# Output projection's stage of an attention + FFN kernel: x loaded ahead into places of its own, the variance of x1 on ScalarE, V's weights requested first

## What was changed

- x of all 16 tiles is fetched again by POOL: tiles 0 to 3 into the old four places, 4 to 7 into the second half of the transposed-x buffer, 8 to 15 into the part of V's buffer that the first gate and up outputs don't use. Tiles 0 to 7 are requested in the last pair of heads, 8 and 9 after attention, 10 to 15 one at each of `lnx(4)` to `lnx(9)`. x1 is made in the same place and isn't overwritten by another x; only tiles 4 to 15 are stored to HBM and read again at the end, 0 to 3 stay.
- DVE no longer takes statistics of x1. The mean of x1 follows from the means of x and of the shifted z; ACT gets a new event `sq(j)`, a Square over 128 x 1024 with a summed output, and POOL makes the scale and shift of it.
- `post_walk()` is reordered: `t2` and `yn` stand ahead of `wo(j)`, with `t2(j - 3)`, `yn(j - 2)` and, from j = 7 on, one `gu` at each j (before: `t2(j - 6)`, `yn(j - 4)`, and `gu` from j = 10 on).
- The gate and up weights of the first four columns are requested at `recip 31` and `scale 31`, not all at `lnx(4)`.
- V's weights are requested at the start without a wait for the first x; SP's requests from x tile 3 on wait until they have landed.

```diff
@@ fill_of (last pair of heads)
                 if j >= 1:
                     pieces.append(("lnx", j - 1))
+                if j >= 2:
+                    pieces.append(("sq", j - 2))
@@ post_walk
         yield ("lnx", j - 1)
-
+        yield ("sq", j - 1)
+
+    yield ("sq", 2)
+    yield ("yn", 0)
+    yield ("yn", 1)
     yield from wo(4)
     yield ("recip", 31)
-    yield ("yn", 0)
-    yield ("yn", 1)
+    yield ("t2", 0)
+    yield ("t2", 1)
+    yield ("yn", 2)
+    yield ("yn", 3)
     yield from wo(5)
+    yield ("t2", 2)
+    yield ("t2", 3)
+    yield ("yn", 4)
     yield from wo(6)
     yield ("scale", 31)
-    yield ("t2", 0)
-    yield ("yn", 2)
-    yield from wo(7)
-    yield ("t2", 1)
-    yield ("yn", 3)
-    for j in range(8, NJ):
+    for j in range(7, NJ):
+        yield ("t2", j - 3)
+        yield ("yn", j - 2)
         yield from wo(j)
-        yield ("t2", j - 6)
-        yield ("yn", j - 4)
-        if j >= 10:
-            yield ("gu", n)
-            n += 1
+        yield ("gu", n)
+        n += 1
...
@@ ScalarE
+            elif ev[0] == "sq":
+                j = ev[1]
+                act.wait_ge(m_x1, j + 1)
+                act.wait_ge(m_nm, j + 1)
+                if j >= 1:
+                    act.wait_ge(m_sqs, j)
+                act.activation(s_junk[:], x2_at(j), AF.Square, bias=lncell(j, 8), scale=1.0,
+                               accum_out=lncell(j, 11)).then_inc(m_sqs, 1)
@@ VectorE, lnx
-                v.wait_ge(m_xl[j % 4], 16 * (j // 4 + 1))
-                v.scalar_tensor_tensor(x_at(j), z_at(j), lncell(j, 1), x_at(j), ALU.mult,
+                v.wait_ge(m_x2[j], 16)
+                v.scalar_tensor_tensor(x2_at(j), z_at(j), lncell(j, 1), x2_at(j), ALU.mult,
                                        ALU.add).then_inc(m_x1, 1)
-                for h in range(2):
-                    v.wait_ge(m_x1, j + 1)
-                    v.bn_stats(bst2_at(j, h), x_at(j)[:, 512 * h:512 * (h + 1)]).then_inc(m_bs, 1)
-                    n["bs"] += 1
-                v.wait_ge(m_bs, n["bs"])
-                v.bn_aggr(agg2[:, 2 * (j % 4):2 * (j % 4) + 2],
-                          bst2[:, 12 * (j % 4):12 * (j % 4) + 12]).then_inc(m_sqs, 1)
@@ GpSimd
-        g.wait_ge(m_xp[0], 16)
         g.dma_start(s_wv[:], dWv[0]).then_inc(m_wv, 16)
...
+            elif ev == ("scale", 27):
+                g.wait_ge(m_qp, 8 * ND)
+                g.wait_ge(m_vp, 2 * NJ)
+                for j in range(8):
+                    x_again(j)
+            elif ev[0] == "lnx" and 4 <= ev[1] < NJ - 6:
+                x_again(ev[1] + 6)
+            elif ev == ("recip", 31):
+                g.wait_ge(m_av, NU)
+                gu_load(0)
+                x_again(8)
+                gu_load(1)
+                x_again(9)
+            elif ev == ("scale", 31):
+                g.wait_ge(m_on, 64)
+                gu_load(2)
+                gu_load(3)
@@ SyncE
         for j in range(NJ):
+            if j == 3:
+                sp.wait_ge(m_wv, 16)
             if j >= 10:
                 sp.wait_ge(m_xn, j - 9)
             sp.dma_start(x0_at(j), dX[128 * j:128 * (j + 1), :]).then_inc(m_xp[j % 10], 16)
...
-        def x_again(j):
-            if j >= 4:
-                sp.wait_ge(m_xs[j % 4], 16 * (j // 4))
-                sp.wait_ge(m_yn, j - 3)
-            else:
-                sp.wait_ge(m_xn, NJ)
-            sp.dma_start(x_at(j), dX[128 * j:128 * (j + 1), :]).then_inc(m_xl[j % 4], 16)
```

More of the change, by code:

```diff
@@ L145, in wo @@
         yield ("lnx", j - 1)
+        yield ("sq", j - 1)
+    yield ("sq", 2)
+    yield ("yn", 0)
+    yield ("yn", 1)
     yield from wo(4)
     yield ("recip", 31)
-    yield ("yn", 0)
-    yield ("yn", 1)
+    yield ("t2", 0)
+    yield ("t2", 1)
+    yield ("yn", 2)
+    yield ("yn", 3)
     yield from wo(5)
+    yield ("t2", 2)
+    yield ("t2", 3)
+    yield ("yn", 4)
     yield from wo(6)
     yield ("scale", 31)
-    yield ("t2", 0)
-    yield ("yn", 2)
-    yield from wo(7)
-    yield ("t2", 1)
-    yield ("yn", 3)
-    for j in range(8, NJ):
-        yield from wo(j)
-        yield ("t2", j - 6)
-        yield ("yn", j - 4)
-        if j >= 10:
-            yield ("gu", n)
-            n += 1
-    yield ("lnx", NJ - 1)
[L167 to L173, removed]
+    for j in range(7, NJ):
+        yield ("t2", j - 3)
+        yield ("yn", j - 2)
+        yield from wo(j)
+        yield ("gu", n)
+        n += 1
+    yield ("t2", NJ - 3)
+    yield ("yn", NJ - 2)
+    yield ("lnx", NJ - 1)
+    yield ("sq", NJ - 1)
+    yield ("gu", n)
+    yield ("t2", NJ - 2)
+    yield ("yn", NJ - 1)
+    yield ("gu", n + 1)
+    yield ("t2", NJ - 1)
+    n += 2
     while n < len(GU_ORDER):
@@ L213, in build_program @@
                        ("xs", 16384), ("xn", 4096), ("bv", 4096), ("bo", 4096), ("cst", 1280),
-                       ("stg", 2048), ("small", 2560)):
+                       ("stg", 2048), ("junk", 2048), ("small", 2496)):
         at[name] = top
@@ L237, in build_program @@
     s_stg = sbuf("s_stg", 1024, BF16, "stg")
-    s_small = sbuf("s_small", 640, F32, "small")
+    s_junk = sbuf("s_junk", 1024, BF16, "junk")
+    s_small = sbuf("s_small", 624, F32, "small")
     s_x0 = sbuf("s_x0", 6144, F32, "p")
@@ L242, in build_program @@
     s_gu = sbuf("s_gu", 8192, BF16, "p")
+    s_xa = sbuf("s_xa", 4096, F32, "xt", 16384)
+    s_xb = sbuf("s_xb", 8192, F32, "v", 16384)
     s_z = sbuf("s_z", 2048, F32, "q2")
@@ L289, in build_program @@
     m_xl = [sem("x_in%d" % i) for i in range(4)]
-    m_xs = [sem("x1_stored%d" % i) for i in range(4)]
+    m_x2 = [sem("x_again%d" % i) for i in range(NJ)]
+    m_xs = [sem("x1_stored%d" % i) for i in range(4, NJ)]
+    m_xr = [sem("x1_again%d" % i) for i in range(4)]
     m_yo = [sem("y_stored%d" % i) for i in range(4)]
@@ L336, in build_program @@
     m_x1 = sem("x1_out")
+    m_nm = sem("x1_mean")
     m_sqs = sem("x1_sq")
@@ L394, in x0_at, with x2_at @@
         return s_x0[:, 1024 * k:1024 * (k + 1)] if k < 6 else s_xs[:, 1024 * (k - 6):1024 * (k - 5)]
+    def x2_at(j):
+        if j < 4:
+            return s_xs[:, 1024 * j:1024 * (j + 1)]
+        if j < 8:
+            return s_xa[:, 1024 * (j - 4):1024 * (j - 3)]
+        return s_xb[:, 1024 * (j - 8):1024 * (j - 7)]
     def xn_at(j):
@@ L718, in act_prog @@
                     act.wait_ge(m_yt, j - 1)
-                act.activation(xn_at(j), x_at(j), AF.Identity, bias=lncell(j, 10),
+                act.activation(xn_at(j), x2_at(j), AF.Identity, bias=lncell(j, 10),
                                scale=lncell(j, 9)).then_inc(m_yn, 1)
@@ L723, in act_prog @@
                 act.wait_ge(m_yt, j + 1)
+                if j == 8 or j == 12:
+                    act.wait_ge(m_xs[j // 2 - 4], 16)
+                    act.wait_ge(m_xs[j // 2 - 3], 16)
                 act.copy(xt_tile(j), bank(4 + j % 2).bitcast(BF16)[:, 0:1024].rearrange(
@@ L737, in act_prog @@
             act.wait_ge(m_rs, 2 * NJ + j + 1)
-            act.wait_ge(m_xl[j % 4], 16 * (4 + j // 4 + 1))
+            if j >= 4:
+                act.wait_ge(m_xr[j % 4], 16 * (j // 4))
             act.activation(x_at(j), x_at(j), AF.Identity, bias=lncell(j, 2),
@@ L903, in dve_prog @@
                 v.wait_ge(m_up, k + 1)
+                if k == 16:
+                    v.wait_ge(m_yn, NJ)
+                    for i in range(4, NJ):
+                        v.wait_ge(m_xs[i - 4], 16)
                 v.tensor_tensor(h_at(hc, 512 * si, 512), s_stg[:, 512 * (k % 2):512 * (k % 2 + 1)],
@@ L950, in wqk_load, with x_again, gu_load @@
             g.dma_start(s_wqk[:, 2048 * (c % 3):2048 * (c % 3 + 1)], dWqk[c]).then_inc(m_wqk[c % 3], 16)
+        def x_again(j):
+            g.dma_start(x2_at(j), dX[128 * j:128 * (j + 1), :]).then_inc(m_x2[j], 16)
+        def gu_load(hc):
+            g.dma_start(s_gu[:, 2048 * (hc % 4):2048 * (hc % 4 + 1)], dWgu[hc]).then_inc(m_gu[hc % 4], 16)
         def wd_load():
@@ L1002, in pool_prog @@
                 rsigma(j, lncell(j, 1), var_at(j), mean_at(j), EPS, ca[:, j:j + 1], m_rs)
-            elif ev[0] == "lnx":
+                g.wait_ge(m_rs, NJ + j + 1)
+                g.tensor_tensor(lncell(j, 8), ca[:, j:j + 1], mx1[:, j:j + 1],
+                                ALU.subtract).then_inc(m_nm, 1)
+            elif ev[0] == "sq":
                 j = ev[1]
                 g.wait_ge(m_sqs, j + 1)
-                if j >= 4:
[L1007 to L1017, removed]
+                step(g.tensor_scalar(lncell(j, 12), lncell(j, 11), 1.0 / D, EPS, ALU.mult, ALU.add))
+                step(g.tensor_tensor(lncell(j, 9), lncell(j, 12), mhalf, ALU.pow))
+                g.tensor_tensor(lncell(j, 10), lncell(j, 8), lncell(j, 9), ALU.mult).then_inc(m_rb, 1)
+            elif ev == ("scale", 27):
[15 more added lines that the diff above has]
+                gu_load(3)
             elif ev[0] == "gu":
@@ L1023, in pool_prog @@
                         g.wait_ge(m_up, k + 1)
```

(20 more changed lines are left out.)

## The computation

```python
# per core: x is [2048, 1024] float32
a  = attention(layernorm(x))          # 16 heads of 64, causal, softmax; then @ Wo + bo
x1 = x + layernorm(a)
h  = silu(layernorm(x1) @ Wg.T) * (layernorm(x1) @ Wu.T)   # 3072 hidden, int weights / 127
y  = x1 + layernorm(h @ Wd.T)
```

## Where the time went without the edit

| what | before |
|---|---|
| time, median of 3 runs | 1147.22 us (1146.97 to 1150.18) |
| profiled execution: time, span of its slowest core | 1146.83 us, 1145.3 us |
| PE busy | 1027.5 us (90%) |
| DVE busy | 434.2 us (38%) |
| ACT busy | 461.9 us (40%) |
| POOL busy | 197.0 us (17%) |
| mean granted TensorE clock, core 5 (the slowest) | 0.971 |
| granted TensorE clock at 580 to 620 us | 0.83 |
| granted TensorE clock at 640 to 1120 us | 1.00 |

### One profiled run, no edit

One profiled execution on the slowest core, in us unless ns is written; L12 is line 12 of the kernel. 1 busy time (PEld: TensorE's weight loads), 2 busy tenths in 40 slices (PEclk: granted clock), 3 DMA queues, 4 the chain that ended last, 5 costly groups with the idle time before them and its releaser, 6 DMA issues.

```text
span 1145.3 us, 16118 instructions; the slowest of 8 cores (1136.3 to 1145.3 us)
## 1 busy us (share of the span) xinstructions
PE 1027.5 (90%) x4952; PEld 414.8 (36%) x4952; DVE 434.2 (38%) x793; ACT 461.9 (40%) x522; POOL 197.0 (17%) x369
## 2 busy tenths in 40 slices
PE   2889889899889898978966999999999999999996
PEld 1433232223222222222322444444444444444443
DVE  2634353543535344443867722211211211222222
ACT  3646656657567767675422441111111111011011
POOL 2552121111202121100433301000000010011101
PEclk9999999999999999988988999999999999999999
DMA  8423101010121102011265427333333231122331
GB/s 223 169 51 62 29 21 38 20 39 11 39 48 29 39 21 44 24 50 64 93 169 169 147 98 136 56 56 56 56 56 56 47 56 19 56 93 92 111 110 56
DMA packets 36209, 80.26 MB, mean 70 GB/s; under 512 B 12896, under 2 KB 13024, under 8 KB 35872
## 3 DMA queue, kind: packets, MB, share of 16 engines
q0 software_dynamic: 9424, 27.27, 14.0%
q1 hardware_dynamic: 26272, 51.79, 13.8%
q10 hardware_dynamic: 432, 0.17, 0.1%
HBM read 89.43 MB, written 17.04 MB: 93 GB/s over the span
## 4 chain that ended last, share of the span: by engine, by line
PE 71%; DMA 9%; DVE 9%; issue 5%; ACT 4%; SPq 1%; POOL 1%; DVEq 0%; ACTq 0%; POOLq 0%
PE ps L651 14%; PE ps L634 13%; PE ps L627 13%; PE ps L568 9%; PE ps L449 8%; PE ps L548 6%; DMA s_xs<-x 5%; PE ps L437 5%; ACT s_p L711 3%; DVE s_oab L852 3%; DVE s_xs L889 2%; DVE s_q L866 1%; PE ps L605 1%; DMA s_wv<-wv 1%; DMA den<-s_oab 1%
## 5 line engine op out<-in xcount | busy, mean ns | idle before, releaser
L711 ACT ACTIVATE s_p<-ps,s_small 128x1024 bf16<-128x1024 f32 (+1 forms) x320 | 307.9, 986 | 157.4 <-PE ps L548 151.7
L568 PE MATMUL ps<-s_p,s_v 128*128 128x512 bf16 (+3 forms) x640 | 182.9, 361 | 43.3 <-DVE s_oab L852 43.3
L634 PE MATMUL ps<-s_xt,s_gu 128*128 128x512 bf16 x768 | 183.1, 382 | 6.6 <-DVE s_h L904 6.6
L627 PE MATMUL ps<-s_xt,s_gu 128*128 128x512 bf16 x768 | 181.4, 379 | 0.0
L651 PE MATMUL ps<-s_wd,s_h 128*128 128x512 bf16 x768 | 165.9, 379 | 0.0
L904 DVE TENSOR_TENSOR s_h<-s_stg,ps 128x512 bf16<-128x512 bf16 x96 | 66.0, 687 | 247.3 <-PE ps L634 247.3
L732 ACT ACTIVATE s_stg<-ps 128x512 bf16<-128x512 f32 x96 | 57.3, 596 | 241.8 <-PE ps L627 241.8
L449 PE MATMUL ps<-s_xt,s_wqk 128*128 128x512 bf16 x512 | 144.7, 387 | 0.0
L548 PE MATMUL ps<-s_q,s_k 64*128 64x512 bf16 (+3 forms) x640 | 118.1, 365 | 7.4 <-ACT s_p L711 5.9
L634 PEld LDWEIGHTS ps<-s_xt,s_gu 128*128 128x128 bf16 x768 | 75.2, 98 | 98.9 <-issue 9.7
L651 PEld LDWEIGHTS ps<-s_wd,s_h 128*128 128x128 bf16 x768 | 75.1, 98 | 90.6
(11 more groups left out here) (65 smaller groups left out, 660.5 us busy)
## 6 DMA issues: line engine op xcount, KB each, us to landing
s_xs<-x SPq DMA_DIRECT2D x36, 512.0 KB, 5.0
s_gu<-wgu POOLq DMA_DIRECT2D x24, 512.0 KB, 5.1
s_r<-inv SPq DMA_DIRECT2D x64, 128.0 KB, 2.8
x<-s_xs SPq DMA_DIRECT2D x16, 512.0 KB, 2.9
y<-s_xs SPq DMA_DIRECT2D x16, 512.0 KB, 2.9
s_x<-x SPq DMA_DIRECT2D x12, 512.0 KB, 16.1
s_wd<-wd POOLq DMA_DIRECT2D x24, 256.0 KB, 5.9
s_wqk<-wqk POOLq DMA_DIRECT2D x8, 512.0 KB, 5.7
```

The costliest lines, as they stand in the source:

```text
L568: m = pe.matmul(bank(4 + i)[:, off:512], v_at(kt, c)[:, 64 * i:64 * i + 128], p_at(u)[:, 512 * i:512 * i + w], start=(u in GROUP_BEGIN), s ...
L627: m = pe.matmul(bank(bg), s_gu[:, 2048 * (hc % 4) + 128 * kc: 2048 * (hc % 4) + 128 * (kc + 1)], xt(si, kc, 0, 512), start=(kc == 0), stop ...
L634: m = pe.matmul(bank(bg + 1), s_gu[:, 2048 * (hc % 4) + 1024 + 128 * kc: 2048 * (hc % 4) + 1024 + 128 * (kc + 1)], xt(si, kc, 0, 512), sta ...
L711: act.activation(dst, src, AF.Exp, bias=nB[:, c:c + 1], scale=QSCALE).then_inc(m_ex, 1)
```

## Measured

Run time went down by 2.6%.

The changed kernel takes 1119.08 us (median of four runs, 1117.47 to 1119.24), against 1148.7 us for the kernel before over its runs beside them: a ratio of 0.9739, with a 95% interval of 0.9718 to 0.9760. The slowest core's span went from 1145.3 to 1117.4 us.

A forecast was written before the change was run, and what follows sets the result against it. The prediction took a loop through memory (load x, make x1, send it off, load again) to bound the kernel where the change acts. It summed 1147.2 - 29 (behind attention) - 4 (start) = 1114 us, range 1104 to 1126.

The forecast's parts named there:

- A loop through memory bounds the stage: From about 591 to 659 us, loading x, making x1 and sending it off before the next load take 7.43 us a turn.
- Places of its own remove the loop: Behind attention, loading x long ahead into its own places removes the 7.43 us loop and leaves TensorE as the limit.
- 29 us in this stage: From attention's end to the thirteenth pair: 638 us at best against 680.71, 43 us less an estimated 14, leaving 29.
- DVE is relieved by losing the statistics of x1: Per tile, DVE loses x1's statistics and ACT gains a pass of about 1.15 us, for which it has room.
- 4 us from the earlier request of V's weights: At the start, V's weights requested some 7 us earlier land earlier, though x from tile 3 waits: 4 us gained.
- ACT's squares, waiting in order for DVE, hold up what stands behind them: Strongest way to slower: exponentials and gate activations delayed, iterations 11 us or more instead of 7.35, near 1152 us; slower 0.03.

## Review

### Why the prediction was right, and where it was not

**The main cause.** Behind attention the kernel before waited for x: DVE spent 21.5 us in nine waits for x between 550 and 660 us, and TensorE, which needs DVE to empty its banks, waited 18.7 us for DVE and ran at a granted clock of 0.83 at 580 to 620 us. The change gives x in time, and TensorE then goes almost without a gap, 7.35 us a tile. It is cured twice: with x fetched ahead into its own places alone the kernel took 1122.7 us, and with the new order alone, x still in four places, 1124.2 us, from about 1149; in both DVE's waits for x are gone. Both runs also request the gate and up weights earlier, as the change does; what that alone is worth was not run, and of the 21.5 us at most one wait of 9.8 us fell beside these weights. Together places and order give 1119.1. Of the remaining 5 us over the order alone most comes from the last pair of heads, which x in its own places shortens from 61 to 57 us; and the places alone lack 4 us of the stage behind attention (108.5 against 104.4 us), where the old list begins with gate and up three tiles later (read from the list, not tested).

**A loop through memory bounds the stage: load of x, x1 on DVE, store, next load, 7.43 us a turn.** Right that late x was the limit, wrong on where it hurt. From tile 10 on a turn, 6.5 to 7.45 us long, stood beside 7.35 us of matmuls a tile (projection, transposition, gate and up), so TensorE lost little although the chain of waits ran through DMA there: it was busy for 38.05 of the 40 us from 620 to 660. The loss lay ahead of it. x1 of tile 4 came 10.9 us after that of tile 3, since SP asked for x only behind the last denominators (its load began at 570.13 us), and x1 of tile 7 came 15.5 us after that of tile 6, since its x took 13.57 us to land while the four gate and up weights, requested at the same time, were being fetched; and up to tile 9 a turn had only 3.9 us of matmuls (projection and transposition) to show for 5.9 us or more. The Trainium skill, DMA: Bandwidth & Descriptors, section "Issuing engines are not separate DMA queues", says that transfers run interleaved on the same 16 engines whichever engine started them; the trace agrees, with 13.57 us for the x that SP requested beside POOL's weights against 4 to 5.5 us for the later ones.

**Places of its own remove the loop.** True, but not only they: with the four places put back into the changed kernel the stage behind attention stayed at 103.4 us (104.4 with the change). Since the normalization stands ahead of the projection in the new list, x is asked for two tiles earlier, and the four places have slack. In the kernel before a place wasn't what the load waited for either. Its chain (core 5) at the longest wait is:

```profile
591.24 0.32 SPq L1060
...
591.60 0.02 SPq L1052
...
591.65 0.02 SPq L1053
...
591.71 13.57 DMA s_xs<-x
```

SP sends x1 off (line 1060), passes the two waits for the place (lines 1052 and 1053) in 0.02 us each and requests x: the request stood behind the store of x1 in SP's list. The step that failed is to credit the places with the whole of a gain that the order brings as well.

**29 us in this stage: 43 at best, less 14 for the start of the pipeline.** It became 22.8 us. The best case was counted from 547.8 us as the end of attention, because the chain of waits leaves TensorE for DVE there; but the last exponential began at 554.3 us on that core, and TensorE had attention's last matmuls to do until about 556. Counted from the last exponential, on the mean of the cores, 90 us of matmuls and the 1.7 us of the thirteenth gate leave 35.5 us of the 127.2 before: that was the best case, some 7 us less than forecast. Of the 104.4 us after they leave 12.7, so the 14 us taken off were nearly right.

**Nothing foreseen for the last pair.** It gave 4.0 us. In the kernel before SP requested x of four tiles right ahead of a group's softmax denominators, which then took 6.08 us to land, where the group before took 1.15; TensorE waited 4.0 us behind them. With x requested earlier by POOL its longest wait there was 2.0 us. That this is the cause is read from the chains, not tested. The gain made up for part of the 6 us missing in the stage behind it, which is luck.

**DVE is relieved by losing the statistics of x1.** This was worth nothing: with the statistics back on DVE the changed kernel took 1119.08 us, the same. In the run with the places alone, where DVE has them too, x1 followed x1 within 5.7 us at tiles 7 to 9, below TensorE's 7.35.

**4 us from the earlier request of V's weights.** It was 0: the first exponential stands at 82.9 us against 82.5, and with the start of before put back the kernel took 1117.55 us, ratio 0.9736 against 0.9739. On the slowest cores (core 5 before, core 2 after) the weights landed 5.9 us earlier and the first V matmuls ran at 16.81 instead of 22.73 us, but the request of x of tile 3 was held until the weights had landed; the transposition that waited for it ran at 28.14 us, the one in the same place before at 28.75, and the V matmuls behind it at 29.14 against 29.20. The wait moved from one transfer to the other.

**ACT's squares, waiting in order for DVE, hold up what stands behind them.** This was named as the way to slower, at 11 us a turn and 1152 us, and it exists, but in the old order only, and smaller: with squares on ScalarE and the old order the kernel took 1140.2 us, at 8.79 us a turn; with the same order and the statistics on DVE (and the start of before, which is worth nothing) 1122.7 us. In the new order normalization and transposed copy stand ahead of the square. The SiLU still stands behind it, and DVE waits 23.5 us for it between 550 and 660 us (0.8 with the statistics on DVE), but the time is the same.

So 1114 us was close to the 1119.1 measured in part by luck: the gain was forecast too large by 6 us in the stage and 4 at the start, and the unforeseen last pair gave back 4. By mean spans the stages make 26.1 us of gain; the slowest core gained 27.9.

### What to carry to other kernels

A chain of waits that runs through DMA costs only what the busy engine loses meanwhile: divide the work of a turn by its length (7.35 of 7.43 us here) before its removal is counted as a gain, and look for the few long waits ahead of the regular ones. When engines walk one common list in order, the place of an event in the list is also the time of its request; a list that moves it two tiles forward was worth as much here as new buffers, and four large requests right ahead of a small one made the small one take 6.08 us instead of 1.15. A blocking operation that is moved to another engine (here the square) has to be put behind what that engine owes to others, or it can turn into a new loop, as it did here at 8.79 us a turn.

### What the runs showed that had not been expected

- Two cures of one wait hardly add: the time was 0.9766 of the kernel before with the places alone, 0.9779 with the order alone, 0.9739 with both.
- One x of 512 KB took 13.57 us to land beside four weights of the same size, where the median of the kernel before was 5.3 us between 560 and 660 us.
- TensorE's clock added to the old loss and to the start: it was granted 0.83 at 580 to 620 us before and 1.00 after (a mean over 20 us of its levels of 1.2 and 2.4 GHz). Before, the 16 matmuls at 579.29 us, behind a wait, took 5.67 us; after, the projections took 3.45. At the start the clock at 20 to 40 us was 0.74 after against 1.00 before (both on core 2; 0.91 after on core 5): TensorE had begun earlier and then waited for x, 1.58 and 2.42 us ahead of two transpositions.
